# A two-layer graph network on one core: first stage reordered, aggregate products spread over four windows, the second dense expert moved into the first one's loop

## What was changed

The first stage takes x in two halves; folds the weights of the attention logits before the transposes; goes into the mixer's chain straight after them, and puts the Z tiles, the other weight fold and the bounds products between the links of this chain. The positions that VectorE builds for the edges are cut in two parts. In the windows the zero products that opened and closed each of the three banks are replaced by a start flag on the first block and one 1-column product; the bounds of the next window are read after the fourth block of this one; the 10 aggregate products of a tile are spread 3, 2, 3, 2 over four windows, the last two of them in the first window of the next group. In the expert part the output products of dense expert 1 follow those of expert 0 in the same loop, before the stream is stored, and the loop at the end is gone. In the last stage the values of the last eight rows are handed over one by one instead of eight at a time.

```diff
@@ -464,22 +466,30 @@
         @block.sync
         def _(sp):
             xv = d["x"].rearrange("(t p) n -> p t n", p=P)
-            sp.dma_start(X[:, :].rearrange("p (t n) -> p t n", t=T), xv).then_inc(s_x, 16)
+            for h in range(2):
+                sp.dma_start(X[:, 5 * D * h:5 * D * h + 5 * D].rearrange("p (t n) -> p t n", t=5),
+                             xv[:, 5 * h:5 * h + 5, :]).then_inc(s_x[h], 16)
+
+            def weights(dst, name, signal):
+                sp.dma_start(dst.rearrange("p (i n) -> p i n", i=KD),
+                             d[name].rearrange("(i p) n -> p i n", p=P)).then_inc(signal, 16)
+
+            weights(WinT, "L0_mix_W_in_T", s_wf)
+            sp.wait_ge(s_const, 1)
+            for h2 in range(2):
+                rows = slice(64 * h2, 64 * h2 + 64)
+                sp.dma_start(bdqk[rows, 4 * h2:4 * h2 + 4], d["L0_mix_W_k"]).then_inc(s_wf, 16)
+                sp.dma_start(bdqk[rows, 8 + 4 * h2:12 + 4 * h2], d["L0_mix_W_q"]).then_inc(s_wf, 16)
+                sp.dma_start(bdv[rows, rows], d["L0_mix_W_v_T"]).then_inc(s_w0, 16)
+            sp.dma_start(binc, d["L0_mix_b_in_col"]).then_inc(s_wf, 16)
             sp.dma_start(raw_dst, d["dst"]).then_inc(s_edges, 16)
             sp.dma_start(raw_src, d["src"]).then_inc(s_edges, 16)
             sp.dma_start(raw_w, d["edge_weight"]).then_inc(s_edges, 16)
-            for dst, name in ((W0, "L0_gnn_W"), (Win, "L0_mix_W_in"), (WinT, "L0_mix_W_in_T"), (Wout, "L0_mix_W_out")):
-                sp.dma_start(dst.rearrange("p (i n) -> p i n", i=KD),
-                             d[name].rearrange("(i p) n -> p i n", p=P)).then_inc(s_w0, 16)
-            sp.wait_ge(s_const, 1)
-            for h2 in range(2):
-                rows = slice(64 * h2, 64 * h2 + 64)
-                sp.dma_start(bdqk[rows, 4 * h2:4 * h2 + 4], d["L0_mix_W_k"]).then_inc(s_w0, 16)
-                sp.dma_start(bdqk[rows, 8 + 4 * h2:12 + 4 * h2], d["L0_mix_W_q"]).then_inc(s_w0, 16)
-                sp.dma_start(bdv[rows, rows], d["L0_mix_W_v_T"]).then_inc(s_w0, 16)
-            sp.dma_start(binc, d["L0_mix_b_in_col"]).then_inc(s_w0, 16)
+            sp.dma_start(boutr, d["L0_mix_b_out"].unsqueeze(0)).then_inc(s_w0, 16)
+            weights(Wout, "L0_mix_W_out", s_w0)
+            weights(W0, "L0_gnn_W", s_w0)
+            weights(Win, "L0_mix_W_in", s_w0)
             sp.dma_start(binr, d["L0_mix_b_in"].unsqueeze(0)).then_inc(s_w0, 16)
-            sp.dma_start(boutr, d["L0_mix_b_out"].unsqueeze(0)).then_inc(s_w0, 16)
...
             act.wait_ge(s_const, CONSTANTS)
             deviation(0)
+            act.wait_ge(s_pe1, 1)
+            act.activation(WF, bank(5, 256), ACT.Copy).then_inc(s_wc, 1)
+            act.activation(qkb, bank(6, 64, 1), ACT.Copy).then_inc(s_wc, 1)
             transpose_copies(0)
 
-            act.wait_ge(s_pe1, 1)
-            act.activation(WF, bank(5, 256), ACT.Copy).then_inc(s_mm, 1)
-            act.activation(qkb, bank(6, 64, 1), ACT.Copy).then_inc(s_mm, 1)
-            for j in range(KD):
-                act.wait_ge(s_pe1, 2 + j)
-                act.activation(VO[:, 512 * j:512 * j + 512], bank(j), ACT.Copy).then_inc(s_mm, 1)
-
+            def output_fold_copy(j):
+                act.wait_ge(s_pe1, (3, 4, 6, 7)[j])
+                act.activation(VO[:, 512 * j:512 * j + 512], bank(j % 2), ACT.Copy).then_inc(s_wc, 1)
+
+            act.wait_ge(s_pe1, 2)
+            act.activation(qlT, PS[HR:2 * HR, 1024:1024 + NP], ACT.Copy).then_inc(s_qlc, 1)
+            act.wait_ge(s_kneg, 1)
+            act.activation(kTe[:, 0:N], PS[0:HR, 1024:1024 + N], ACT.Exp, bias=kneg, accum_out=ksum).then_inc(s_kexp, 1)
+            for j in range(2):
+                output_fold_copy(j)
+            act.wait_ge(s_qsub, 1)
+            act.activation(qrow, qrow, ACT.Exp).then_inc(s_qexp, 1)
+            for j in range(2, KD):
+                output_fold_copy(j)
             with act.Fori(0, T // 2) as pair:
                 for k in range(2):
                     act.wait_ge(s_z, pair * 2 + (k + 1))
                     act.activation(ZF[:, ds((pair * 2 + k) * D, D)], bank(k), ACT.Copy).then_inc(s_zc, 1)
-
-            act.wait_ge(s_pe1, 6)
-            act.activation(qlT, PS[HR:2 * HR, 1024:1024 + NP], ACT.Copy).then_inc(s_qlc, 1)
-            act.wait_ge(s_kneg, 1)
-            act.activation(kTe[:, 0:N], PS[0:HR, 1024:1024 + N], ACT.Exp, bias=kneg, accum_out=ksum).then_inc(s_kexp, 1)
-            act.wait_ge(s_qsub, 1)
-            act.activation(qrow, qrow, ACT.Exp).then_inc(s_qexp, 1)
...
-            v.wait_ge(s_x, 16)
-            for t in range(T):
+            for t in range(T):
+                if t % 5 == 0:
+                    v.wait_ge(s_x[t // 5], 16)
...
+            under_win = (4096 - EQ0) // (WIN // 2)
+            qv = qrow.rearrange("p (a r) -> p a r", r=KR)
+            qb = qmax.unsqueeze(2).to_broadcast([P, T * HEADS, KR])
+            v.wait_ge(s_pe1, 2)
+            v.wait_ge(s_qlc, 1)
+            v.tensor_reduce(kneg, PS[0:HR, 1024:1024 + N], AX.X, ALU.max, negate=True).then_inc(s_kneg, 1)
+            v.memset(kTe[:, N:NP], 0.0).then_inc(s_mm, 1)
+
+            v.wait_ge(s_pe1, 5)
+            link(v.tensor_reduce(qmax, bank(6, 320).rearrange("p (a r) -> p a r", r=KR), AX.X, ALU.max))
+            v.tensor_tensor(qv, bank(6, 320).rearrange("p (a r) -> p a r", r=KR), qb, ALU.subtract).then_inc(s_qsub, 1)
+
             v.wait_ge(s_bp, 1)
-            dT = bank(2, 384).rearrange("p (c e) -> p c e", c=3)
...
+            half_way = (under_win + NBV) // 2
+            places(under_win, half_way)
...
             v.wait_ge(s_pe1, 14)
             v.tensor_copy(Mx, bank(5, 512, HR)).then_inc(s_mm, 1)
+            places(half_way, NBV)
             places(0, under_win)
             with v.Fori(0, T // 2) as pair:
                 for k in range(2):
                     t = pair * 2 + k
                     v.wait_ge(s_mix, t + 1)
-                    v.tensor_tensor(X[:, ds(t * D, D)], bank(k), X[:, ds(t * D, D)], ALU.add).then_inc(s_mixa, 1)
+                    v.tensor_tensor(X[:, ds(t * D, D)], bank(2 + k), X[:, ds(t * D, D)], ALU.add).then_inc(s_mixa, 1)
             stage_barrier(v, 0)
...
                 one_hots(t * GROUP)
                 sum_parts(t * GROUP - 1, 1)
-                add_aggregate(t - 2)
                 one_hots(t * GROUP + 1)
                 sum_parts(t * GROUP, 0)
-                aggregate_statistics(t - 2)
+                add_aggregate(t - 2)
                 one_hots(t * GROUP + 2)
                 sum_parts(t * GROUP + 1, 1)
+                aggregate_statistics(t - 2)
                 one_hots(t * GROUP + 3)
                 sum_parts(t * GROUP + 2, 0)
             link.leave(T - 2)
...
             for t in range(T):
-                v.wait_ge(s_oy, 2 * t + 1)
+                v.wait_ge(s_oy, 3 * t + 1)
                 v.tensor_tensor(X[:, D * t:D * t + D], bank(3), X[:, D * t:D * t + D], ALU.add).then_inc(s_oa, 1)
                 if t % 2 == 0:
                     choose(t // 2, range(OHS, T))
                     number_rows(t // 2)
                     choose(t // 2 + 1, range(OHS))
-                v.wait_ge(s_oa, 2 * t + 1)
-                v.wait_ge(s_oy, 2 * t + 2)
-                add_dense(t, 4, 0)
+                for e in range(DENSE):
+                    v.wait_ge(s_oa, 3 * t + e + 1)
+                    v.wait_ge(s_oy, 3 * t + e + 2)
+                    add_dense(t, 4 + e, e)
             choose(PACKED - 1, range(OHS, T))
             number_rows(PACKED - 1)
             for c in range(PACKED):
@@ -1155,9 +1182,6 @@
                                     ALU.mult).then_inc(s_yg, 1)
             for t in range(T):
                 v.wait_ge(s_xr[t // 5], 16 * 5)
-                v.wait_ge(s_oy, 2 * T + t + 1)
-                add_dense(t, 3 + t % 2, 1)
-                v.wait_ge(s_oa, 2 * T + t + 1)
                 last = row_statistics(t)
             link(last)
...
+                    final = t == T - 1 and h == PH - 1
                     for g in range(TK * h, TK * h + TK):
                         n = t * GPT + g
                         v.wait_ge(s_gat[n % SLOTS], 16 * (n // SLOTS + 1))
@@ -1326,9 +1351,14 @@
                         last = v.tensor_tensor_reduce(out=down, in0=xcur[k], in1=down, scale=1.0,
                                                       scalar=0.0, op0=ALU.mult, op1=ALU.add,
                                                       accum_out=inner[:, g:g + 1])
-                    link(last)
-                    v.scalar_tensor_tensor(vals[:, TK * h:TK * h + TK], inner[:, TK * h:TK * h + TK], 0.0,
-                                           soft[k][:, TK * h:TK * h + TK], ALU.max, ALU.mult).then_inc(s_vals, 1)
+                        if final:
+                            link(last)
+                            v.scalar_tensor_tensor(vals[:, g:g + 1], inner[:, g:g + 1], 0.0, soft[k][:, g:g + 1],
```

(189 more changed lines are left out.)

20 lines of the change are left out of this document (9 added, 11 removed).

## The program it belongs to

```
h  = layernorm(x)
agg = segment_sum((h @ W)[src] * edge_weight, dst)          # graph branch, W 512x512
x  += relu(agg)
# linear attention, 8 heads of 64, W_q and W_k 64x4
m  = h @ W_in + b_in
q, k, v = softmax_r(m W_q), softmax_n(m W_k), m W_v          # per head
x  += (q (k^T v)) @ W_out + b_out
h2 = layernorm(x)
# eight experts, each takes its 512 best nodes out of 1250
probs = softmax_n(h2 @ Wr);  vals, idx = top_k(probs.T, 512)
x[idx_e] += vals_e * (gelu(h2[idx_e] @ W1_e + b1_e) @ W2_e + b2_e)
```

## Where the time went without the edit

| what | value |
|---|---|
| time of the profiled execution | 1946.17 us |
| its span | 1944.5 us |
| mean granted TensorE clock | 0.938 |
| TensorE busy | 1707.4 us (88%) |
| VectorE busy | 1268.7 us (65%) |
| GpSimd busy | 931.8 us (48%) |
| ScalarE busy | 412.6 us (21%) |
| first stage | 0 to 144 us |
| adjacency windows | 147 to 487 us |
| dense expert 0 and the choice of rows | 589 to 650 us |
| end of the expert part, dense expert 1 | 768 to 786 us |
| last stage, gathers | 1050 to 1944 us |

### Its profile

How to read it: one execution, slowest core, us unless ns; L and a number is a source line. 1 busy time by engine, 2 the same in 40 slices (tenths; PEclk the granted TensorE clock), 3 DMA queues, 4 the chain that set the end, 5 groups by cost and what they waited for, 6 DMA issues and landing times.

```text
span 1944.5 us, 28428 instructions
## 1 busy us (share of the span) xinstructions
PE 1707.4 (88%) x8675; PEld 934.6 (48%) x8675; DVE 1268.7 (65%) x3337; ACT 412.6 (21%) x992; POOL 931.8 (48%) x1130
## 2 busy tenths in 40 slices
PE   5979999999789997999998689889898898989777
PEld 3328777877343443444445435434353443434332
DVE  4439888887465212820242897888878788897754
ACT  2100000000210120200122234333333333333222
POOL 1007666655301252000000577777777777777773
PEclk9979999999786798999999799999999999999999
DMA  4000000000402485200001699999999999999995
GB/s 154 0 0 2 2 2 2 2 2 2 141 1 76 105 195 101 87 0 0 0 0 66 253 393 408 409 409 409 409 409 408 408 394 409 401 396 410 402 410 229
DMA packets 118863, 384.42 MB, mean 198 GB/s; under 512 B 14189, under 2 KB 19693, under 8 KB 118747
## 3 DMA queue, kind: packets, MB, share of 16 engines
q0 software_dynamic: 97536, 348.17, 47.0%
q1 hardware_dynamic: 21210, 34.70, 5.1%
HBM read 368.73 MB, written 14.09 MB: 197 GB/s over the span
## 4 chain that ended last, share of the span: by engine, by line
PE 56%; DVE 13%; DMA 12%; issue 5%; POOL 4%; ACT 2%; DVEq 0%; POOLq 0%; SPq 0%; ACTq 0%
PE PS L1503 12%; PE PS L1794 11%; DMA ARENA<-in_L_ffn_w_dram,WREG 8%; PE PS L1489 5%; PE PS L1672 5%; DVE ARENA L1326 4%; PE PS L1586 3%; POOL ARENA L674 2%; PE PS L1608 2%; PE PS L1619 2%; PE PS L1553 2%; PE PS L1709 2%; PE PS L1660 2%; PE PS L1694 2%; PE PS L1682 2%
## 5 line engine op out<-in xcount | busy, mean ns | idle before, releaser
L674 POOL DMA_INDIRECT ARENA<-in_L_ffn_w_dram,WREG x416 | 410.1, 986 | 430.0 <-DVE WREG L1301 291.4
L1794 PE MATMUL PS<-ARENA 128*128 128x512 f32 x832 | 390.2, 619 | 80.2 <-ACT ARENA L822 80.2
L822 ACT ACTIVATE ARENA<-ident,WREG 128x128 f32<-128x128 f32 x640 | 231.4, 396 | 527.1 <-DVE WREG L1330 332.5
L596 POOL TENSOR_TENSOR XNT<-WREG,wparts 128x128 bf16 x400 | 217.1, 566 | 251.1 <-issue 141.5
L1794 PEld LDWEIGHTS PS<-ARENA 128*128 128x128 f32 x832 | 160.4, 197 | 286.8 <-issue 167.9
L1503 PEld LDWEIGHTS PS<-XNT,WREG 128*128 128x128 bf16 x2800 | 163.7, 98 | 36.1 <-issue 32.8
L1007 DVE TENSOR_SCALAR WREG<-iota,edgef,windows 128x1280 bf16<-128x1280 int16 x280 | 168.1, 655 | 16.4 <-PE PS L1503 16.1
L1503 PE MATMUL PS<-XNT,WREG 128*128 128x128 bf16 x2800 | 173.7, 219 | 0.0
L1326 DVE CUSTOM_DVE_ANT_0 ARENA<-wparts,ARENA 128x512 f32<-128x512 f32 x208 | 136.6, 690 | 45.7 <-DMA ARENA<-in_L_ffn_w_dram,WREG 45.3
L1326 DVE CUSTOM_DVE_ANT_0 ARENA<-edgef,ARENA 128x512 f32<-128x512 f32 x208 | 135.4, 690 | 35.3 <-DMA ARENA<-in_L_ffn_w_dram,WREG 35.1
L1794 PE MATMUL PS<-XNT,ARENA 128*128 128x512 f32 x224 | 109.4, 625 | 23.3 <-ACT ARENA L822 23.3
(11 more groups left out here) (354 smaller groups left out, 2319.5 us busy)
## 6 DMA issues: line engine op xcount, KB each, us to landing
ARENA<-in_L_ffn_w_dram,WREG POOLq DMA_INDIRECT x416, 11.6
ARENA<-in_L_ffn_W_dram SPq DMA_DIRECT2D x12, 512.0 KB, 5.0
WREG<-in_L_mix_w_qkv_T_dram SPq DMA_DIRECT2D x1, 3072.0 KB, 10.2
X<-in_x_dram SPq DMA_DIRECT2D x1, 2560.0 KB, 11.0
norm_rows<-XN SPq DMA_DIRECT2D x10, 256.0 KB, 3.2
stream_rows<-X SPq DMA_DIRECT2D x10, 256.0 KB, 2.1
X<-stream_rows SPq DMA_DIRECT2D x10, 256.0 KB, 4.5
out_dram<-X SPq DMA_DIRECT2D x9, 256.0 KB
```

Of the source, the lines that this page charges most:

```text
L596: return pool.tensor_tensor(ohd[o].rearrange("p (q c) -> p q c", q=4), eq32[:, ds(b * WIN, WIN)].unsqueeze(1).to_broadcast([P, 4, WIN]), w ...
L674: pool.indirect_dma_start(slot[n % SLOTS], None, d["L1_ffn_w"], bass.IndirectOffsetOnAxis(ap=rowid[k][:, g:g + 1], axis=0)).then_inc(s_gat ...
L822: act.activation(diag[g % 4], ident[:, :], ACT.Copy, scale=vals[:, g:g + 1]).then_inc(s_dg, 1)
L1794: last = mm(bank(6 + k), diag[g % 4], slot[(t * GPT + g) % SLOTS][:, D:2 * D], start=g == 0, stop=g == GPT - 1)
```

## Expected

TensorE was taken to bound every stretch the change touches; first stage -20, windows -16, dense expert 1 +6 and last head -5 gave -35 us, so 1912 us, between 1893 and 1930 in 8 cases of 10.

## Timing with the edit

Faster: a run takes 2.6% less time than it did.

The changed kernel takes 1896.11 us (median of 4 runs, 1894.29 to 1897.97) against 1947.05 us before (4 runs): a ratio of 0.9742, 95% interval 0.9725 to 0.9758, or 50.9 us less. The profiled execution took 1895.77 us, with a span of 1894.0 us and a mean granted clock of 0.949.

The account below looks back on a forecast made before the run.

Parts of the forecast that it names:

- The failed step: Dense expert 1: end loop shrinks, about -11 us; its 20 products join the dense loop, +17; net +6 us.
- should lift the clock for the rest too: Dense expert loop: more heavy work between tiny counting products should raise TensorE's clock; 20 products still taken at +17 us.
- The first stage: Start to end of mix loop: earlier start, filled waits and a steadier clock were to save 20 us.
- The head start: Start of the first stage: halved loads of x and folds ahead of the transposes, about 6 us off.
- Filled waits and a steadier clock: First stage: Z tiles in the chain's waits fill about 8 us idle, and keeping the clock up saves about 6 more.
- the closing mix loop would stay at the lower clock: End of the first stage: the loop of 32-row products was left at the half clock level, with no gain booked.
- The windows: Adjacency windows: fewer zero products and a shorter pause save 0.4 us in each of 40 windows, -16 us.
- The end of the last stage: Last head: the final eight rows' products overlap the dot products, partly at half clock, -5 us.

## Review

### Why the prediction was right in direction and range and wrong in its one large cost

The forecast was 1912 us, range 1893 to 1930; measured were 1896.1 us, 3 us inside the lower end. It had the side right, and undersized the gain: 35 us forecast, 50.9 measured. The main cause of the outcome is that TensorE spends less time in layer 0. The largest piece, 23.4 us, lies in the first stage, where the ten large products h @ W (the Z tiles) now fill the waits between the mixer's small products: idle time went from 12.2 to 1.8 us and the granted clock from 0.86 to 0.97. Another 13.0 us lie in the adjacency windows and 8.3 in the expert part; 4.9 lie at the end of the last stage. Three of the parts were each taken back alone, and their stretches grew by 13.4 (Z tiles out of the waits), 11.3 (zero products and reading of the bounds back) and 8.1 us (dense expert 1 back at the end), 32.8 of the 50.9 us. The earlier start of the first stage and the end of the last stage were not taken back alone; what is said of them is read from the two traces.

**The failed step: what the joined expert loop costs.** The forecast gave 11 us back at the end of the expert part (it was 11.1) and charged 17 us for 20 more products in the loop, the price at full clock on top of an unchanged loop. The loop grew by 2.8 us, from 62.6 to 65.4. It had run at a granted clock of 0.62 with TensorE busy 60 of 62.6 us, and the added full-height products (128 rows) lifted the clock to 0.90, so the old products got faster by nearly what the new ones cost. In the kernel before, making expert 0's products twice, and nothing else, gave the same 65.35 us and the same 0.90; with expert 1's products taken out of the changed loop again it was 62.5 us at 0.62. The forecast had the mechanism in words ("should lift the clock for the rest too") and then booked almost none of it: 14 of the 16 us that it missed are here. The Trainium skill, page "TensorE: Matmul & The Clock Gate", section "HAM oscillation — how this bites in real kernels", blames idle gaps between bursts of products for a lowered clock; here the clock stood at 1.2 GHz through 32 us of the old loop (616 to 648 us) with 0.63 us of idle time, so idle time alone does not explain it. A wait did lower it elsewhere: with the Z tiles moved away from the closing loop of the first stage, TensorE waited 5.56 us and the granted clock fell from 1.00 to 0.50 within that wait.

**The first stage** was forecast at 20 us and gave 23.4. The head start (x in two halves, folds ahead of the transposes) was put at 6 us and gave 3.8 (35.0 to 31.2): the statistics began 2.8 us earlier (12.01 to 9.25), but the folds waited for their last small operand until 15.0 us, ran 7.8 us instead of 4.4, and held up transposes whose input was ready. Filled waits and a steadier clock were put at 14 us and gave 19.6: 10.4 of idle time (12.2 to 1.8 us) and 9.2 of clock (0.86 to 0.97). With the Z tiles taken out of the waits again this stretch grew by 13.4 us, with 8.3 us of idle time back. That the closing mix loop would stay at the lower clock was wrong: its ten 32-row products took 11.1 instead of about 15.5 us, behind three Z tiles and around a fourth. With the Z tiles moved away from it, eight of its products alone took 14.02 us and TensorE waited 5.56 us for VectorE's edge operands, which those tiles had covered.

**The windows** were forecast at 0.4 us for each of 40, 16 us in all, and gave 13.0. The rate nearly held in the steady part (12.9 us over 35 windows, 0.37 each), but the first five windows, which carry no aggregate products, are paced by VectorE, not by TensorE as the forecast had it for every stretch: VectorE is busy in all of the 34.06 us, and they took 34.5 us before (147.11 to 181.58) and 34.4 after (123.94 to 158.31). The six zero products and the pause to read the bounds are the cause of the gain: with both back the windows took 347.2 us, 11.3 more; the two were not parted. The spread of the aggregates over four windows, although it is named in the change, gave nothing: with the old places the kernel took 1896.6 us and the windows 333.9. The Trainium skill, page "PSUM — Partial Sum Buffer", section "The four PSUM rules", says that a product with the first flag clears the written marks of the whole bank and that a later one overwrites where the mark is clear; by that, one flagged product of the four that share a bank can do the work of a zero product over all of it. The trace agrees as far as time goes: from the start of a window's closing product to the next edge product it is 0.03 us with the flag and 0.75 us with the zero products and the reading of the bounds.

That these two misses cancel in the sum is luck: the first stage gave 3.4 us more than forecast and the windows 3.0 less.

**The end of the last stage**, where the values of the last eight rows are now handed over one by one, was forecast at 5 us and gave 4.9: from the last value to the end 13.0 us became 8.0. Six of the sixteen matmul instructions run before the last value is there, and the other ten at full clock, 4.45 us for them instead of 8.85 us for sixteen, of which about 3 us had run at a granted clock of 0.50.

### What to carry to other kernels

Where an engine is busy all the time at half its clock, price added or removed work by the loop's total at the clock that the new mix will have, not by the rows of the slow loop plus the new work: here 20 full-size products cost 2.8 us. A chain of small dependent products is a place to put independent large ones, which can pay twice, by the idle time and by the clock; but look also at what another engine was hiding behind the large ones before they are moved. Of a change with several parts, take each one back alone: here the one that the title named, the spread of products, was worth nothing, and one that it did not name, the zero products with the reading of the bounds, 11 us.

### What the runs showed that I had not expected

- 20 matmul products of 128 x 512 in f32 were added to a busy loop for 2.8 us; at the full clock their own rows are 0.9 us each.
- The clock can rest at 1.2 GHz with no idle time to speak of: for 32 us in the old loop of dense expert 0 (0.63 us idle), and through eight back-to-back 32-row products, 14.02 us, when the mix loop stood alone; of the 13.48 us of eight such products in the kernel before, all but about the first 0.6 us were at 1.2 GHz.
- The granted clock fell in two ways in the same loop: within a wait of 5.56 us when the Z tiles were moved away, and within the fifth 32-row product in the changed kernel, where TensorE had been busy for 4.53 of 4.60 us.
- The weight folds, moved to be the first products of the kernel, took 7.8 us for what took 4.4 us behind the transposes, which ate part of their head start. The granted clock reads 1.00 in both places, and the DMA engines were fully busy (share 1.05) in the first; which of clock, start or DMA traffic slowed them stays open.
